# Decoder layer on one core: a v projection at the start takes the place of products with ones, and a q and k projection goes ahead of a unit's scores

**Profiler page.** How to read it: one execution, slowest core, us unless ns; L and a number is a source line. 1 busy time by engine, 2 the same in 40 slices (tenths; PEclk the granted TensorE clock), 3 DMA queues, 4 the chain that set the end, 5 groups by cost and what they waited for, 6 DMA issues and landing times.

```text
span 393.3 us, 11431 instructions
## 1 busy us (share of the span) xinstructions
PE 367.6 (93%) x4374; PEld 269.0 (68%) x4374; DVE 287.4 (73%) x936; ACT 240.2 (61%) x384; POOL 277.2 (70%) x369
## 2 busy tenths in 40 slices
PE   7889999999999999999999999999999999997821
PEld 5777777777777777777777777777877764553310
DVE  3778877777888777897888877865336547698896
ACT  2476677666776667766677666745131555879841
POOL 4499988987778797888888877879456404224675
PEclk9999999999999999999999999999999999999985
DMA  7211121221111112112221111111000000000001
GB/s 245 52 16 29 30 50 17 32 42 25 26 20 19 16 30 48 29 29 29 37 48 17 16 18 29 17 15 16 13 2 15 0 2 2 2 0 2 29 27 53
DMA packets 48293, 11.24 MB, mean 29 GB/s; under 512 B 39536, under 2 KB 47344, under 8 KB 48240
## 3 DMA queue, kind: packets, MB, share of 16 engines
q1 hardware_dynamic: 48096, 10.39, 14.4%
q10 hardware_dynamic: 144, 0.13, 0.1%
HBM read 5.12 MB, written 1.05 MB: 16 GB/s over the span
## 4 chain that ended last, share of the span: by engine, by line
PE 84%; DVE 7%; ACT 3%; issue 2%; DMA 2%; SPq 1%; POOLq 0%; POOL 0%; DVEq 0%; ACTq 0%
PE banks L200 18%; PE banks L167 17%; PE banks L249 10%; PE banks L830 8%; PE banks L221 5%; PE banks L173 5%; PE banks L149 5%; PE banks L874 3%; PE banks L887 2%; PE banks L185 2%; PE banks L853 2%; PE banks L187 2%; PE banks L810 2%; DMA neg_mask<-causal 1%; DVE top L1132 1%
## 5 line engine op out<-in xcount | busy, mean ns | idle before, releaser
L421 DVE CUSTOM_DVE_ANT_0 unused<-banks,neg_mask 128x512 bf16<-128x512 f32 (+3 forms) x256 | 112.6, 486 | 42.2 <-PE banks L149 41.9
L340 ACT ACTIVATE probs<-banks 128x768 f32<-128x768 f32 (+1 forms) x96 | 84.8, 884 | 59.6 <-PE banks L173 59.5
L200 PE MATMUL banks<-probs,v_nat 128*32 128x512 f32 (+3 forms) x1024 | 74.7, 433 | 0.0
L570 POOL TENSOR_TENSOR attn_t<-attn_t,r_neg 128x512 f32<-128x512 f32 x32 | 41.7, 1304 | 32.2 <-DMA r_neg<-r_neg 32.2
L200 PEld LDWEIGHTS banks<-probs,v_nat 128*32 128x32 f32 x1024 | 34.4, 110 | 38.1 <-issue 32.0
L549 POOL TENSOR_SCALAR_AFFINE_SELECT probs<-probs 128x256 f32<-128x256 f32 x128 | 50.9, 410 | 13.3 <-ACT probs L340 13.0
L1029 POOL TENSOR_TENSOR rstd<-var_e,halves 128x4 f32<-128x4 f32 (+1 forms) x16 | 14.3, 896 | 56.5 <-DVE var_e L1106 56.2
L167 PE MATMUL banks<-q_hi,k_hi 64*128 64x256 f32 (+3 forms) x256 | 43.5, 334 | 1.6 <-ACT probs L340 1.6
L173 PE MATMUL banks<-shift,ones_r 64*128 64x256 f32 (+3 forms) x256 | 41.6, 319 | 1.1 <-DMA shift<-neg_max 1.1
L347 ACT ACTIVATE attn_t<-banks 128x512 f32<-128x512 f32 x32 | 19.1, 598 | 38.6 <-PE banks L200 38.6
L167 PE MATMUL banks<-q_lo,k_hi 64*128 64x256 f32 (+3 forms) x256 | 41.6, 319 | 0.0
(11 more groups left out here) (136 smaller groups left out, 855.3 us busy)
## 6 DMA issues: line engine op xcount, KB each, us to landing
shift<-neg_max SPq DMA_DIRECT2D x256, 0.5 KB, 2.0
r_neg<-r_neg SPq DMA_DIRECT2D x64, 64.0 KB, 2.0
attn_t<-w_qkv SPq DMA_DIRECT2D x1, 1152.0 KB, 8.0
x_s<-x_nat SPq DMA_DIRECT2D x8, 128.0 KB, 2.7
attn_t<-xT SPq DMA_DIRECT2D x3, 256.0 KB, 8.2
wo_s<-wo SPq DMA_DIRECT2D x4, 128.0 KB, 2.6
out<-y_out SPq DMA_DIRECT2D x2, 256.0 KB, 2.0
out<-y_out SPq DMA_DIRECT2D x4, 128.0 KB, 1.7
```

Of the source, the lines that this page charges most:

```text
L200: last = mm(o_ps[QUARTER[2 * part + h], j * T:S], v_nat[:, v // 2 % 2, j, v % 2, h * D + part * Q:h * D + (part + 1) * Q], p_of(v, j, h, 0 ...
L340: nc.scalar.activation(probs[:, v % 2, AT[j]:AT[j] + 2 * n].rearrange("p (h s) -> p h s", h=2), st[:, :, 0:n], ACT.Exp, scale=D ** -0.5).t ...
L421: last = V.tensor_tensor_reduce(out=unused[:, h, at:at + n], in0=max_banks(v, k)[:, h, at:at + n], in1=neg_mask[:, S - n:S], scale=-1.0, s ...
L570: nc.gpsimd.tensor_tensor(attn, attn, r_neg[:, v % 2, :], ALU.mult).then_inc(product_out, 1)
```

**Starting point.**

| what | value |
|---|---|
| time, median of 3 runs | 396.06 us (395.45 to 396.86) |
| the profiled execution's own time | 395.69 us |
| its span in the profile | 393.3 us |
| TensorE matmuls busy (PE) | 367.6 us, 93% of the span |
| VectorE busy (DVE) | 287.4 us, 73% |
| GpSimd busy (POOL) | 277.2 us, 70% |
| ScalarE busy (ACT) | 240.2 us, 61% |
| PE's share of the chain that ended last | 84% |

**Task.**

```python
def attn(x, Wq, Wk, Wv, bq, bk, bv, Wo, bo):          # x (4, 512, 128), W (16, 128, 64)
    q = jnp.einsum('bse,hed->bhsd', x, Wq) + bq[None, :, None, :]
    k = jnp.einsum('bse,hed->bhsd', x, Wk) + bk[None, :, None, :]
    v = jnp.einsum('bse,hed->bhsd', x, Wv) + bv[None, :, None, :]
    scores = jnp.einsum('bhsd,bhtd->bhst', q, k) / 8.0
    scores = jnp.where(causal, scores, -jnp.inf)
    out = jnp.einsum('bhst,bhtd->bhsd', jax.nn.softmax(scores, axis=-1), v)
    return out.transpose(0, 2, 1, 3).reshape(4, 512, 1024) @ Wo + bo
x = layernorm(x + attn(x, ...))
x = layernorm(x + cross_attn(x, ctx, ctx, ...))
x = layernorm(x + fp8_linear(x, ...))
```

**Modification.** Ahead of slot 0, six pairs of products with ones become both parts of unit 1's v projection, a wait for the second row maximum, and three pairs of products with ones into the banks of the scores. Slot 0 no longer holds that v projection. In slot 1 the first part of unit 3's q and k projection stands ahead of unit 1's first scores; before, it stood behind them and behind the first maxima of unit 2. All other slots keep their order, and so do the other engines.

```diff
             def slot(u):
+                if u == 1:
+                    project(u + 2, 0)
                 if has(u):
                     scores(u, 0)
                 if has(u + 1):
                     maxima(u + 1, 0)
-                if has(u + 2):
+                if has(u + 2) and u != 1:
                     project(u + 2, 0)
                 if u == LAST - 1:
                     bias()
                     context_keys()
-                if has(u + 1):
+                if u and has(u + 1):
                     values(u + 1, 0)
                 if has(u):
                     scores(u, 1)
                 if has(u + 1):
                     maxima(u + 1, 1)
-                if has(u + 1):
+                if u and has(u + 1):
                     values(u + 1, 1)
                 if has(u + 2):
                     project(u + 2, 1)
...
             project(1, 1)
             maxima(0, 2)
             pe.wait_ge(v_out, 1)
-            warm(6, banks[:, 6:8, :])
+            values(1, 0)
+            values(1, 1)
+            pe.wait_ge(max_out, 2)
+            warm(3, st)
             for u in range(LAST):
                 slot(u)
```

**Effect.** The kernel now needs 0.55% more time.

The changed kernel takes 398.12 us (median of 8 runs) against 395.96 us before (8 runs too, among them the 3 whose median of 396.06 us stands above): a ratio of 1.0055, 95% interval 1.0043 to 1.0068, about 2.2 us slower. The profiled execution took 398.28 us, its span is 395.9 us against 393.3.

What follows compares the result with a forecast made beforehand. TensorE's stream was taken to set the end: scores 1.6 us later, then the second group at 25.5 instead of 24.07 us, so slot 1 ends about 1.45 us later, unabsorbed. Forecast 397.5 us, range 396.7 to 398.5.

Steps and rivals of the forecast that it cites:

- TensorE sets the end, so a delay in slot 1 is not won back: From 21.80 us on TensorE has no further wait up to 60 us; a shift in slot 1 moves the end equally.
- putting the v projection where products with ones stood saves nothing at the start, and its removal from slot 0 brings VectorE and ScalarE only 0.15 us forward: Ahead of slot 0, first scores still await the maxima's DMA; in slot 0, ScalarE and VectorE come only 0.15 us earlier.
- the moved projection waits for k_lo, and unit 1's scores start 1.6 us later: Slot 1: projection starts near 22.7 us, takes 0.68 us; unit 1's scores start near 23.4 instead of 21.80.
- the lost filler leaves a second wait, and in all slot 1 ends 1.45 us later: Slot 1: projection no longer fills the wait for exponentials; second group at 25.5 instead of 24.07, end about 1.45 us later.
- the products behind the wait were costed at their old durations: Slot 1: exponential put 1.18 us after the scores' start, taking 0.81 us, plus 0.15 us signalling, as before the change.
- The way to the other side, a remainder that comes a full 1 us earlier: VectorE's remainders come about 1 us earlier, projection mostly fits the old gap: 396.1 us, no change; chance of same 0.29.

**Why the prediction was right in direction and short in size.**

The changed kernel is 2.2 us slower because one q and k projection, moved ahead of unit 1's scores, waits 2.3 us for k_lo, a remainder of k that VectorE has ready only at 22.64 us. By the traces the order costs about 1.46 us, and the granted clock of TensorE, which falls to half behind that wait, about 1.02 us more. By the medians of the times it is 1.5 and 0.7 us: with the gap filled by products that nobody reads the kernel took 397.45 us, between 395.96 and 398.12.

- **Forecast: TensorE sets the end, so a delay in slot 1 is not won back.** Right. In the trace slot 2 starts 2.6 us later than before and the span is 2.6 us longer (395.9 against 393.3); from 30 to 320 us TensorE is busy 288.9 of 290 us in both kernels.
- **Forecast: putting the v projection where products with ones stood saves nothing at the start, and its removal from slot 0 brings VectorE and ScalarE only 0.15 us forward.** Right. Counted from the first product with `shift` (the row maxima) in slot 0, the remainder k_lo starts 0.21 us earlier than before (6.37 us behind it, 6.58 before). With this half of the change alone the kernel takes 395.82 us, a ratio of 0.9999 (0.9989 to 1.001).
- **Forecast: the moved projection waits for k_lo, and unit 1's scores start 1.6 us later.** Right: k_lo runs from 21.89 to 22.64 us, the projection starts at 22.78 (0.14 us of signalling, where about 0.1 was put), the scores at 23.55; counted as above they are 1.62 us later. The moved projection alone, with the v projection at its old place, makes the kernel 398.79 us, a ratio of 1.0064 (1.0039 to 1.0089).
- **Forecast: the lost filler leaves a second wait, and in all slot 1 ends 1.45 us later.** Right for the order, but not the whole price. With products of ones in the gap, where nothing changes but that TensorE works while it waits, the second wait is there (0.24 us, for the exponentials) and slot 2 starts 1.46 us later than before; the time is then 397.45 us, a ratio of 1.003 (1.0018 to 1.0041). That 1.45 and 1.46 meet so closely is in part luck: unit 1's second group of scores starts 1.31 us later there, not 1.43, and another 0.15 us comes behind it. In the changed kernel itself no second wait shows: slow products keep TensorE busy until 26.23 us, and the exponentials end at 26.17.
- **The step that failed: the products behind the wait were costed at their old durations.** The sum took the 1.18 us from the start of unit 1's scores to their exponentials from rows at full clock. In the changed kernel the clock reads 0.50 from 24 to 27 us; unit 1's first scores take 1.51 us (23.55 to 25.06) instead of 0.95, and the exponentials start 1.81 us behind the scores' start (25.36), against 1.09 us with the gap filled (23.67 to 24.76). The fall of the clock had no term in the sum; it measured 1.02 us at slot 2 (2.48 us of delay, 1.46 with the gap filled). So 1.45 us was forecast where 2.2 were measured; that 398.12 us still lies in the range of 396.7 to 398.5 is owed to the range's width and not to a step of the sum.
- **The way to the other side, a remainder that comes a full 1 us earlier,** did not happen: 0.21 us. VectorE makes k_lo behind q_lo and then the last row maxima of unit 1 (20.78 to 21.89 us), in an order that the change left alone; q_lo itself waits for ScalarE's q_hi, behind the exponentials and the copy of v. A k_lo ahead of those row maxima was not tried.

The slow products are a matter of the clock alone: a pair of 256 columns took 0.21 to 0.22 us from start to start at a granted clock of 0.50 and 0.11 to 0.12 us at 1.00. The Trainium skill ("TensorE: Matmul & The Clock Gate", "Back-to-back issue gap") gives N ÷ 1.2 GHz cold and N ÷ 2.4 GHz + 2.5 ns warm as the isolated gap of a single product, from which we estimate 213 and 109 ns for N = 256. The traces agree if a pair counts as one gap: its two products use different halves of the array's rows and start within 0.07 us of each other in the traces.

What stays open: why the clock fell 0.9 us after the work began again in the changed kernel and 0.1 us after it with the projection moved alone, and why the filling gave back 1.02 us between two traces but 0.7 us between the medians. Only one profile of each kernel was taken.

**What to carry to other kernels.**

Before an operation moves to the front of an in-order queue, look up when the last thing it waits for is ready: here the gap of 1.2 us was no room for the projection, since the banks it writes came free 0.9 us after the gap had ended. An operation that waits at the front holds up what was ready behind it, and it stops filling the wait that it filled before; count both. And where a change lengthens an idle stretch of TensorE, look at the granted clock in the windows behind it: products that nobody reads, set into the gap, tell the two costs apart in one run. Here they gave back 0.7 us of the 2.2 (1.0 by the traces); the cost of the order, 1.5 us, stayed.

**What the runs showed of the hardware.**

An idle stretch of 2.33 us was followed by a granted clock of half for about 3.4 us, in both profiled kernels that had it (23.64 to 27.06 us in the changed kernel, 22.74 to 26.16 us with the projection moved alone). With the stretch filled down to 0.47 us, and behind stretches of 1.24 and 1.26 us (before, and with the v projection alone), it stayed at 1.00 in the profiled executions. The fall came while TensorE was already working again, so the slow products stand behind the wait and not in it. Near the end of the kernel before, in a stretch of 5.98 us, the clock fell during the wait, at about 380.8 us, and reads 0.50 from there to the end.

The time of the unchanged kernel goes with the clock too: of its 22 executions beside the experiments, 9 had a mean granted clock of 0.983 or 0.984 and a median of 395.53 us, 13 had 0.976 to 0.980 and a median of 396.17 us. All 8 executions of the changed kernel lie at 0.980 or below; with the gap filled 8 of 11 are at 0.983 or 0.984. Where the clock falls in those executions of the unchanged kernel isn't known, since its profiled one is of the first kind (0.984); the fall near the end, seen in every profile taken, is in these means too, so a mean alone doesn't say where the clock was low.
